# Statistics of two sequences in one instruction, and y of four more units normalised on VectorE

## The chip, the cores and the metric

The kernel runs on one core of a Trainium2 chip. A core has five engines that run their own instruction streams and meet through semaphores: TensorE (PE in the profile; its weight loads are PEld), VectorE (DVE), ScalarE (ACT), GpSimd (POOL) and SyncE (SP), which here issues most transfers. The metric is device time in microseconds of one execution; smaller is better.

## The reference, cut to what matters

Two blocks of linear attention, conditioned on a vector for each sequence, follow each other. The input x has 32 sequences of 128 positions with 128 features. One block:

```python
xn = layernorm(x) * scale + bias            # over the 128 features of each position
q, k, v = xn @ Wq + bq, xn @ Wk + bk, xn @ Wv + bv
k, v = masked(k), masked(v)                 # by position
q = softmax(q, within each head)            # 16 heads in block 0, 8 in block 1
k = softmax(k, over the positions)
attn = einsum('bhse,bhsd->bhed', k, v)
y = einsum('bhtd,bhed->bhte', q, attn)
h = layernorm(y) * (1 + film_scale) + film_shift    # again over the 128 features
x = x + silu(h) @ W_out + b_out
```

Each layernorm needs a mean and a variance for every position, so two sets of statistics for each sequence in each block: those of x and those of y.

## The kernel before

Positions lie on the 128 partitions, features along the free axis. The work is cut into 18 units of two or four sequences: units 0 to 8 are block 0 (2, 2, then seven of 4), units 9 to 17 block 1 (seven of 4, then 2, 2). All of a unit's data stay on the chip. A unit passes through some thirty steps on four engines, and most tiles have two buffers, so about two units are under way at each step.

The order of the steps on each engine is written out by hand at the end of the engine's block, as a long row of calls such as `y_scale(3); y_sums_of(3); attn_of(4)`. Each engine takes its row strictly in order. Each step first waits for the counters of the steps that it depends on (`wait(dve, "qrsum", u + 1)`), and its last instruction raises its own counter. `ELSEWHERE` lists which units' steps run on another engine than usual, so that waits look at the right counter.

The steps that the change touches are these.

- Statistics of x. DVE makes them in two halves, `x_sums_a` and `x_sums_b` (line 472): one `bn_stats` for each sequence over its 128 features, which leaves six numbers, three for the elements at even places (count, mean, sum of squared differences) and three for those at odd places. `x_stat_of` (line 488) joins the two halves of each sequence with one `bn_aggr` into mean and variance. ACT's `x_adjust` (lines 661 and 662) adds the epsilon and turns the sign of the mean; POOL raises the variance to the power -1/2 (`x_rstd_of`, line 316) and normalises (`x_norm`, line 325).
- y. PE's `y_of` leaves y unscaled in PSUM, DVE takes the reciprocal of the softmax sums (`q_rsum_of`) and multiplies (`y_scale`, line 576), which writes `y_sb`, [128, 512], one sequence behind the other. `y_sums_of` (line 586) and `y_stat_of` (line 594) are the same two steps of statistics. ACT's `y_adjust` (or DVE's `y_adjust_dve`, line 495, for units 16 and 17), POOL's power (`y_rstd_of`, line 333) and POOL's `y_norm` (line 342) follow. For units 16 and 17 DVE does the normalisation itself (`y_norm_dve`, line 504). PE's `y_transposes` (line 949) waits for it.
- POOL also normalises k in most units (`k_norm`, line 351) and makes constant tables in the first part of the program (`heads`, `spreads`, `out_bias`, `mask_parts_1`).

Around them DVE runs, for every unit, `x_low`, `attn_of`, `k_max`, `q_max`, `silu` (tile h_t, two inputs in SBUF), `k_rsum_of` and `residual`.

## Time and profile before

| what | value |
|---|---|
| time, median of 3 runs | 139.39 us (139.23 to 139.45) |
| the profiled execution: time | 139.38 us |
| its span on the core | 137.4 us |
| busy: PE, PEld | 128.4, 108.5 us |
| busy: DVE, ACT, POOL | 122.3, 111.3, 118.0 us |
| instructions: DVE, ACT, POOL | 454, 413, 240 |
| granted clock of PE, mean | 0.996 |

The span is the time between the first and the last record on the core; the rest of the time lies around it. Busy times are the time in which at least one instruction of the engine is recorded. Records of neighbours overlap a little, so what an instruction takes of its engine is better read from its start to the next start than from its own duration. Ends of matmuls are modelled, so PE's busy time says little. Transfers matter in the first 20 us (x comes in) and the last 30 (results go out).

### The profile page before, as it was taken

To read this page: it belongs to the slowest core of one execution; us is meant where nothing else is said; L and a number is where in the kernel's file an instruction comes from. 1 tells how busy PE (TensorE), PEld (TensorE's weight loads), DVE (VectorE), ACT (ScalarE), POOL (GpSimd) and SP (SyncE) were. 2 spreads that over 40 slices of the span, in tenths; PEclk is the share of its full clock that TensorE was granted. 3 is DMA by queue.
4 is the path that set the end of the run, shared out by engine and by line. 5 is a ranking of instruction groups with operands and counts; after the bars stand their busy time and mean duration, and the time that the engine had idled before them with its cause. 6 is when DMAs were issued, how large, how long until landed. Compare 5 with 4: busy or idle time off the path is not lost.

```text
span 137.4 us, 4101 instructions
## 1 busy us (share of the span) xinstructions
PE 128.4 (93%) x1147; PEld 108.5 (79%) x1147; DVE 122.3 (89%) x454; ACT 111.3 (81%) x413; POOL 118.0 (86%) x240
## 2 busy tenths in 40 slices
PE   6899999999999999999799999999999999989762
PEld 2557797678988798889598889779798989988531
DVE  3889987989999999999979998989999799899951
ACT  3248663999798999979769999999999999896830
POOL 7899995889999999999999999999987899878110
PEclk9999999999999999999999999999999999999998
DMA  3699300000000000000000000000001002111333
GB/s 112 178 290 324 86 5 0 5 0 0 5 2 5 0 2 0 5 0 2 0 5 2 2 5 0 2 0 0 5 25 54 5 0 79 58 56 46 100 115 92
DMA packets 9768, 5.74 MB, mean 42 GB/s; under 512 B 476, under 2 KB 9618, under 8 KB 9746
## 3 DMA queue, kind: packets, MB, share of 16 engines
q1 hardware_dynamic: 9666, 5.46, 13.5%
q8 instruction: 9, 0.15, 0.4%
q14 instruction: 13, 0.11, 0.3%
q10 hardware_dynamic: 80, 0.03, 0.1%
HBM read 3.39 MB, written 2.10 MB: 40 GB/s over the span
## 4 chain that ended last, share of the span: by engine, by line
POOL 58%; issue 16%; PE 13%; DVE 4%; ACT 3%; DMA 2%; POOLq 1%; ACTq 1%
POOL yn L342 18%; POOL xn L325 14%; POOL y_rstd L333 10%; POOL ekn_t L351 9%; POOL x_rstd L316 6%; DMA mask_i<-in_mask_dram 2%; PE b_kv L928 1%; PE b_out L831 1%; PE b_xt L841 1%; ACT ek_t L717 1%; PE b_y L941 1%; POOLq L40 1%; DVE x_sums L472 1%; PE b_out L802 1%; PE b_v L949 1%
## 5 line engine op out<-in xcount | busy, mean ns | idle before, releaser
L325 POOL TENSOR_SCALAR xn<-xs,x_adj,x_rstd 128x128 f32<-128x128 f32 x64 | 29.5, 472 | 1.0
L342 POOL TENSOR_SCALAR yn<-y_sb,y_adj,y_rstd 128x128 f32<-128x128 f32 x60 | 28.6, 488 | 1.0
L707 ACT ACTIVATE u_t<-b_v,film_b,film_a 128x128 f32<-128x128 f32 x64 | 24.6, 478 | 3.6 <-PE b_v L949 3.2
L717 ACT ACTIVATE ek_t<-b_k,k_nmax 128x128 f32<-128x128 f32 x64 | 22.9, 386 | 0.4 <-DVE k_nmax L540 0.3
L333 POOL TENSOR_TENSOR y_rstd<-y_adj,neg_half 128x4 f32<-128x4 f32 (+1 forms) x18 | 17.7, 982 | 5.7 <-DVE y_adj L495 3.7
L941 PE MATMUL b_y<-attn,eq_t 128*128 128x144 f32 (+1 forms) x128 | 19.0, 289 | 0.5 <-DVE attn L525 0.4
L351 POOL TENSOR_SCALAR ekn_t<-ek_t,k_rsum 128x128 f32<-128x128 f32 x48 | 16.9, 367 | 2.5 <-DVE k_rsum L562 2.4
L966 PEld LDWEIGHTS b_out<-w_raw,h_t 128*128 128x128 f32 x128 | 16.7, 191 | 1.5 <-DVE h_t L554 0.9
L966 PE MATMUL b_out<-w_raw,h_t 128*128 128x128 f32 x128 | 17.4, 276 | 0.5 <-DVE h_t L554 0.3
L316 POOL TENSOR_TENSOR x_rstd<-x_adj,neg_half 128x4 f32<-128x4 f32 (+1 forms) x18 | 16.9, 940 | 0.9 <-ACT x_adj L662 0.9
L941 PEld LDWEIGHTS b_y<-attn,eq_t 128*128 128x128 f32 x128 | 16.5, 190 | 1.0 <-DVE attn L525 0.6
L472 DVE BATCH_NORM_STATS2 x_sums<-xs 128x6 f32<-128x128 f32 x64 | 14.7, 272 | 1.6 <-DMA xs<-in_x_dram 1.5
L717 ACT ACTIVATION_READ_ACCUMULATOR ek_t<-b_k,k_nmax 128x1 f32 x64 | 14.3, 225 | 0.0
L586 DVE BATCH_NORM_STATS2 y_sums<-y_sb 128x6 f32<-128x128 f32 x64 | 14.0, 278 | 0.2
L525 DVE TENSOR_TENSOR attn<-b_kv,same_head 128x512 f32<-128x512 f32 (+1 forms) x18 | 11.1, 619 | 2.6 <-PE b_kv L928 2.5
L601 DVE TENSOR_TENSOR xs<-b_out,xs 128x512 f32<-128x512 f32 (+1 forms) x18 | 11.1, 616 | 1.8 <-PE b_out L966 1.6
L697 ACT ACTIVATE eq_t<-b_q 128x512 f32<-128x512 f32 (+1 forms) x18 | 10.4, 580 | 2.6 <-PE b_q L892 2.6
L692 ACT ACTIVATE xh_t<-b_xt 128x512 f16<-128x512 f32 (+1 forms) x18 | 10.4, 579 | 2.5 <-PE b_xt L841 2.4
L540 DVE TENSOR_REDUCE k_nmax<-b_k 128x4 f32<-128x512 f32 (+1 forms) x18 | 11.1, 615 | 1.4 <-PE b_k L862 1.4
L514 DVE SCALAR_TENSOR_TENSOR xl_t<-b_xt,xh_t 128x512 f16<-128x512 f32 (+1 forms) x18 | 11.2, 620 | 0.8 <-ACT xh_t L692 0.6
L554 DVE SCALAR_TENSOR_TENSOR h_t<-tanh_t,u_t 128x512 f32<-128x512 f32 (+1 forms) x18 | 11.8, 654 | 0.1
L547 DVE TENSOR_REDUCE q_nmax<-b_q 128x64 f16<-128x512 f32 (+3 forms) x18 | 11.1, 615 | 0.7 <-PE b_q L872 0.7
(134 smaller groups left out, 373.9 us busy)
## 6 DMA issues: line engine op xcount, KB each, us to landing
xs<-in_x_dram SPq DMA_DIRECT2D x7, 256.0 KB, 4.0
out_dram<-xs SPq DMA_DIRECT2D x7, 256.0 KB, 2.3
w_emb<-in_emb_w_dram SPq DMA_DIRECT2D x1, 512.0 KB, 6.0
w_raw<-in_weights_dram SPq DMA_DIRECT2D x2, 192.0 KB, 4.6
xs<-in_x_dram SPq DMA_DIRECT2D x2, 128.0 KB, 2.3
out_dram<-xs SPq DMA_DIRECT2D x2, 128.0 KB, 1.8
out_bias_rep<-in_vectors_dram SPq DMA_DIRECT2D x1, 128.0 KB, 6.3
w_raw<-in_weights_dram SPq DMA_DIRECT2D x2, 64.0 KB, 5.5
```

The costliest lines, as they stand in the source:

```text
L316: nc.gpsimd.tensor_tensor(x_rstd[p][:, 0:n], x_adj[p][:, 1, 0:n], neg_half[:, 0:n], ALU.pow).then_inc(S["xrstd"], 1)
L325: last = nc.gpsimd.tensor_scalar(xn[p][:, i, :], slots(u)[:, i, :], x_adj[u % XS][:, 0, i:i + 1], x_rstd[u % XS][:, i:i + 1], ALU.add, ALU ...
L333: nc.gpsimd.tensor_tensor(y_rstd[p][:, 0:n], y_adj[p][:, 1, 0:n], neg_half[:, 0:n], ALU.pow).then_inc(S["yrstd"], 1)
L342: last = nc.gpsimd.tensor_scalar(yn[u % DEEP][:, i, :], y_sb[p][:, one(i)], y_adj[p][:, 0, i:i + 1], y_rstd[p][:, i:i + 1], ALU.add, ALU.mult)
L351: last = nc.gpsimd.tensor_scalar(ekn_t[p][:, one(i)], ek_t[p][:, one(i)], k_rsum[p][:, i:i + 1], 1.0, ALU.mult, ALU.mult)
L472: ins = nc.vector.bn_stats(x_sums[u % XS][:, i, :], slots(u)[:, i, :])
L554: nc.vector.scalar_tensor_tensor(out=wide(h_t[p], u), in0=wide(tanh_t[p], u), scalar=1.0, in1=wide(u_t[p], u), op0=ALU.add, op1=ALU.mult). ...
L586: last = nc.vector.bn_stats(y_sums[u % 2][:, i, :], y_sb[u % 2][:, one(i)])
L707: last = nc.scalar.activation(u_t[u % 2][:, one(i)], b_z[:, one(i)], ACT.Identity, bias=film_b[:, col:col + 1], scale=film_a[:, col:col + 1])
L717: last = nc.scalar.activation(ek_t[p][:, one(i)], b_k[:, one(i)], ACT.Exp, bias=k_nmax[p][:, i:i + 1], accum_out=k_sum[p][:, i:i + 1])
L941: last = mm(b_y[:, i, 0:w], eq_t[p][:, one(i)], attn[l][p][:, i, :], start=True, stop=True)
L966: last = mm(b_out[:, one(i)], h_t[p][:, one(i)], w_raw[:, l, O], start=False, stop=(i == n - 1))
```

## The change

Three things change, and the rows of calls on every engine are written in another order.

First, statistics. One `bn_stats` now reads two sequences with their elements in turn: an element of the first, the same element of the second, and so on. What the instruction keeps for even places then belongs to the first sequence, and what it keeps for odd places to the second. So one instruction over 256 elements gives the statistics of two sequences, and the `bn_aggr` that joined even and odd places falls away. The third number is the sum of squared differences, so the steps that add the epsilon also multiply by 1/128. For x the two sequences lie 512 bytes apart in `xs`, and the access pattern (`pair`) goes back and forth between them.

Second, y is written with two sequences' elements in turn (`in_turn`), so that its statistics read 256 elements in a row. `y_scale` writes each sequence at a step of two elements, in one instruction for two sequences (before: one for the whole unit), and the normalisation, on POOL or DVE, reads each sequence at a step of two.

Third, `y_norm` of units 3, 6, 9 and 12 moves from POOL to DVE (`y_norm_dve`). Their power stays on POOL, their adjustment on ACT.

```diff
-ELSEWHERE = {"yadj": {"dve": (16, 17)}, "z": {"dve": (16, 17)}, "ekn": {"act": (3, 6, 10, 13)}}
+ELSEWHERE = {"yadj": {"dve": (16, 17)}, "z": {"dve": (3, 6, 9, 12, 16, 17)}, "ekn": {"act": (3, 6, 10, 13)}}
...
+        def pair(ap, i):
+            return ap[:, i:i + 2, :].rearrange("p s d -> p d s")
+        def in_turn(ap):
+            return ap.rearrange("p (g d s) -> p g s d", d=128, s=2)
+        def pair_stat(stat, i):
+            return flat(stat[:, i:i + 2, :])
...
-                    last = nc.gpsimd.tensor_scalar(yn[u % DEEP][:, i, :], y_sb[p][:, one(i)], y_adj[p][:, 0, i:i + 1],
+                    last = nc.gpsimd.tensor_scalar(yn[u % DEEP][:, i, :], in_turn(y_sb[p][:, :])[:, i // 2, i % 2], y_adj[p][:, 0, i:i + 1],
...
-                for i in which:
-                    ins = nc.vector.bn_stats(x_sums[u % XS][:, i, :], slots(u)[:, i, :])
...
-                for i in range(UNITS[u][2]):
-                    last = nc.vector.bn_aggr(x_stat[u % XS][:, i, :], x_sums[u % XS][:, i, :])
-                last.then_inc(S["xstat"], 1)
+                for i in firsts:
+                    last = nc.vector.bn_stats(pair_stat(x_stat[u % XS], i), pair(slots(u), i))
+                return last
+            def x_stat_a(u):
+                x_stat_of(u, range(0, UNITS[u][2] - 2, 2))
+            def x_stat_b(u):
+                x_stat_of(u, (UNITS[u][2] - 2,)).then_inc(S["xstat"], 1)
...
-                nc.vector.tensor_scalar(y_adj[p][:, 1, 0:n], y_stat[p][:, 0:n, 1], EPS, 1.0, ALU.add, ALU.mult
+                nc.vector.tensor_scalar(y_adj[p][:, 1, 0:n], y_stat[p][:, 0:n, 2], 1.0 / D, EPS, ALU.mult, ALU.add
...
-                    last = nc.vector.tensor_scalar(yn[u % DEEP][:, i, :], y_sb[p][:, one(i)], y_stat[p][:, i, 0:1],
+                    last = nc.vector.tensor_scalar(yn[u % DEEP][:, i, :], in_turn(y_sb[p][:, :])[:, i // 2, i % 2], y_stat[p][:, i, 1:2],
...
-                nc.vector.tensor_tensor(
-                    wide(y_sb[p], u).rearrange("t (b h e) -> t b h e", b=n, h=h),
-                    b_y[:, 0:n, 0:128].rearrange("t b (h e) -> t b h e", h=h),
...
+                for i in range(0, n, 2):
+                    last = nc.vector.tensor_tensor(
+                        in_turn(y_sb[p][:, :])[:, i // 2].rearrange("t b (h e) -> t b h e", h=h),
+                        b_y[:, i:i + 2, 0:128].rearrange("t b (h e) -> t b h e", h=h),
...
-                for i in range(UNITS[u][2]):
-                    last = nc.vector.bn_stats(y_sums[u % 2][:, i, :], y_sb[u % 2][:, one(i)])
-                last.then_inc(S["ysums"], 1)
...
-                for i in range(UNITS[u][2]):
-                    last = nc.vector.bn_aggr(y_stat[u % 2][:, i, :], y_sums[u % 2][:, i, :])
+                for i in range(0, UNITS[u][2], 2):
+                    last = nc.vector.bn_stats(pair_stat(y_stat[u % 2], i), y_sb[u % 2][:, i * 128:i * 128 + 256])
...
-                nc.scalar.activation(adj[:, 1, 0:n], stat[:, 0:n, 1], ACT.Copy, bias=EPS)
-                nc.scalar.activation(adj[:, 0, 0:n], stat[:, 0:n, 0], ACT.Copy, scale=-1.0).then_inc(S[name + "adj"], 1)
+                nc.scalar.activation(adj[:, 1, 0:n], stat[:, 0:n, 2], ACT.Copy, bias=EPS, scale=1.0 / D)
+                nc.scalar.activation(adj[:, 0, 0:n], stat[:, 0:n, 1], ACT.Copy, scale=-1.0).then_inc(S[name + "adj"], 1)
...
-            y_scale(3); y_sums_of(3); attn_of(4); k_rsum_of(5); residual(1); q_max(6); y_stat_of(3); x_sums_a(9)
...
+            y_scale(4); residual(1); y_stat_of(4); y_norm_dve(3); x_low(7); k_rsum_of(6); x_stat_a(9); attn_of(5)
...
```

The order is shown at three places. In these rows "x2" or "x4" counts equal instructions in a row; the names are the tiles, written before "<-", read behind it.

DVE before, from the reciprocal of unit 4's softmax sums to its statistics of y (the rows at lines 472 and 488 are the statistics of x of unit 9):

```order
L568 RECIPROCAL q_rsum<-b_y 128x64
L472 BN_STATS x_sums<-xs 128x6 x2
L488 BN_AGGR x_stat<-x_sums 128x2 x4
L576 TENSOR_TENSOR y_sb<-b_y,q_rsum 128x512
L514 SCALAR_TENSOR_TENSOR xl_t<-b_xt,xh_t 128x512
L554 SCALAR_TENSOR_TENSOR h_t<-tanh_t,u_t 128x512
L562 RECIPROCAL k_rsum<-k_sum 128x4
L586 BN_STATS y_sums<-y_sb 128x6 x4
L594 BN_AGGR y_stat<-y_sums 128x2 x4
```

DVE in the changed kernel, from the same reciprocal; the row at line 508 is the normalisation of unit 3:

```order
L572 RECIPROCAL q_rsum<-b_y 128x64
L581 TENSOR_TENSOR y_sb<-b_y,q_rsum 128x2x128 x2
L599 TENSOR_TENSOR xs<-b_out,xs 128x256
L592 BN_STATS y_stat<-y_sb 128x6 x2
L508 TENSOR_SCALAR yn<-y_sb,y_stat,y_rstd 128x128 x4
L518 SCALAR_TENSOR_TENSOR xl_t<-b_xt,xh_t 128x512
L566 RECIPROCAL k_rsum<-k_sum 128x4
```

The aggregates are gone, y is scaled by two instructions, and between the statistics of y of unit 4 and the low half of x of unit 7 (xl_t) stand four new instructions that wait for POOL's power of unit 3.

POOL before, from the power of x of unit 8 (x_rstd) to the power of y of unit 4 (y_rstd):

```order
L316 TENSOR_TENSOR x_rstd<-x_adj,neg_half 128x4
L333 TENSOR_TENSOR y_rstd<-y_adj,neg_half 128x4
L325 TENSOR_SCALAR xn<-xs,x_adj,x_rstd 128x128 x4
L342 TENSOR_SCALAR yn<-y_sb,y_adj,y_rstd 128x128 x4
L316 TENSOR_TENSOR x_rstd<-x_adj,neg_half 128x4
L333 TENSOR_TENSOR y_rstd<-y_adj,neg_half 128x4
```

POOL in the changed kernel, between the same two steps:

```order
L328 TENSOR_TENSOR x_rstd<-x_adj,neg_half 128x4
L345 TENSOR_TENSOR y_rstd<-y_adj,neg_half 128x4
L337 TENSOR_SCALAR xn<-xs,x_adj,x_rstd 128x128 x4
L305 CAST ob<-out_bias_rep 128x128
L306 TENSOR_TENSOR ob<-out_bias_rep,ob 64x128
L315 TENSOR_SCALAR mrest<-mask_f 96x128
L316 CAST mask_stack<-mrest 96x128
L317 TENSOR_TENSOR mrest<-mrest,mask_stack 96x128
L318 CAST mpart<-mrest 96x128
L319 COPY mask_stack<-mpart 32x128
L320 TENSOR_TENSOR mask_stack<-mrest,mpart 32x128
L345 TENSOR_TENSOR y_rstd<-y_adj,neg_half 128x4
```

Of unit 3 only the power is left (the first y_rstd); its four normalisations (L342 above) are gone, the power of x of unit 9 comes after these rows, and the bias and mask tables of block 1 (ob, mrest, mask_stack) now stand here, which before came earlier.

DVE before, at the end of the program, from the scaling of y of unit 17 to its normalisation:

```order
L576 TENSOR_TENSOR y_sb<-b_y,q_rsum 128x256
L586 BN_STATS y_sums<-y_sb 128x6 x2
L601 TENSOR_TENSOR xs<-b_out,xs 128x512
L594 BN_AGGR y_stat<-y_sums 128x2 x2
L554 SCALAR_TENSOR_TENSOR h_t<-tanh_t,u_t 128x512
L495 TENSOR_SCALAR y_adj<-y_stat 128x2
L554 SCALAR_TENSOR_TENSOR h_t<-tanh_t,u_t 128x256
L504 TENSOR_SCALAR yn<-y_sb,y_stat,y_rstd 128x128 x2
```

DVE in the changed kernel, the same stretch:

```order
L581 TENSOR_TENSOR y_sb<-b_y,q_rsum 128x2x128
L592 BN_STATS y_stat<-y_sb 128x6
L599 TENSOR_TENSOR xs<-b_out,xs 128x512
L499 TENSOR_SCALAR y_adj<-y_stat 128x2
L558 SCALAR_TENSOR_TENSOR h_t<-tanh_t,u_t 128x512
L558 SCALAR_TENSOR_TENSOR h_t<-tanh_t,u_t 128x256
L508 TENSOR_SCALAR yn<-y_sb,y_stat,y_rstd 128x128 x2
```

One statistics instruction stands for four instructions, and the adjustment of unit 17 (y_adj) now comes ahead of both h_t instead of between them.

## Rows read from the trace of the kernel before

**Rows 1.** Page: busy us, share and instructions; chain that ended last, by engine
```profile
PE 128.4 (93%) x1147; PEld 108.5 (79%) x1147; DVE 122.3 (89%) x454; ACT 111.3 (81%) x413; POOL 118.0 (86%) x240
...
POOL 58%; issue 16%; PE 13%; DVE 4%; ACT 3%; DMA 2%; POOLq 1%; ACTq 1%
```

**Rows 2.** Busy us by stretch: PE, PEld, DVE, ACT, POOL, then clock, DMA, GB/s
```profile
8.00:30.00 22.00, 21.58 (x188) 16.48 (x187) 19.18 (x84) 15.57 (x66) 19.14 (x45) 1.00 0.31 94
30.00:60.00 30.00, 30.00 (x292) 26.43 (x290) 29.35 (x104) 27.91 (x105) 29.23 (x56) 1.00 0.01 2
60.00:90.00 30.00, 29.16 (x277) 25.49 (x277) 28.52 (x105) 26.58 (x100) 29.56 (x57) 1.00 0.01 2
90.00:120.00 30.00, 29.68 (x291) 26.86 (x290) 27.50 (x94) 28.94 (x114) 27.34 (x55) 1.00 0.08 24
```

**Rows 3.** Timeline, DVE, 25 to 49 us: start, us, line, operation, out<-in
```profile
25.56 0.36 DVE L488 BATCH_NORM_AGGREGATE x_stat<-x_sums 128x2 f32<-128x6 f32 x4
25.85 0.83 DVE L472 BATCH_NORM_STATS2 x_sums<-xs 128x6 f32<-128x128 f32 x4
26.60 0.67 DVE L514 SCALAR_TENSOR_TENSOR xl_t<-b_xt,xh_t 128x512 f16<-128x512 f32 x1
...
45.25 0.66 DVE L576 TENSOR_TENSOR y_sb<-b_y,q_rsum 128x512 f32<-128x512 f32 x1
45.82 0.68 DVE L514 SCALAR_TENSOR_TENSOR xl_t<-b_xt,xh_t 128x512 f16<-128x512 f32 x1
46.42 0.68 DVE L554 SCALAR_TENSOR_TENSOR h_t<-tanh_t,u_t 128x512 f32<-128x512 f32 x1
...
47.13 0.86 DVE L586 BATCH_NORM_STATS2 y_sums<-y_sb 128x6 f32<-128x128 f32 x4
48.02 0.38 DVE L594 BATCH_NORM_AGGREGATE y_stat<-y_sums 128x2 f32<-128x6 f32 x4
48.31 0.66 DVE L525 TENSOR_TENSOR attn<-b_kv,same_head 128x512 f32<-128x512 f32 x1
```

**Rows 4.** Groups by line and form, DVE: count, busy us, mean ns of one, idle before
```profile
L472 DVE BATCH_NORM_STATS2 x_sums<-xs 128x6 f32<-128x128 f32 x64 | 14.7, 272 | 1.6 <-DMA xs<-in_x_dram 1.5
...
L576 DVE TENSOR_TENSOR y_sb<-b_y,q_rsum 128x512 f32<-128x512 f32 x14 | 9.5, 681 | 0.2
...
L576 DVE TENSOR_TENSOR y_sb<-b_y,q_rsum 128x256 f32<-128x256 f32 x4 | 1.7, 416 | 0.1
...
L504 DVE TENSOR_SCALAR yn<-y_sb,y_stat,y_rstd 128x128 f32<-128x128 f32 x4 | 1.2, 341 | 0.6 <-POOL y_rstd L333 0.6
...
L388 DVE TENSOR_REDUCE pick<-ident 128x32 bf16<-128x128 f32 x1 | 0.4, 352 | 0.0
```

**Rows 5.** Timeline, POOL, 45 to 50 us
```profile
45.86 2.26 POOL L325 TENSOR_SCALAR xn<-xs,x_adj,x_rstd 128x128 f32<-128x128 f32 x4
48.10 1.73 POOL L342 TENSOR_SCALAR yn<-y_sb,y_adj,y_rstd 128x128 f32<-128x128 f32 x4
```

**Rows 6.** Timeline, DVE and then POOL, 4 to 5 us
```profile
4.11 0.66 DVE L419 TENSOR_SCALAR mask_stack<-mask_i 32x128 bf16<-32x128 int32 x1 [0.23 <-DMA mask_i<-in_mask_dram]
4.70 0.23 DVE L421 TENSOR_SCALAR valid_raw<-mask_i 32x128 f32<-32x128 int32 x1
...
4.09 0.61 POOL L272 TENSOR_SCALAR_AFFINE_SELECT spread<-spread 128x512 f16<-128x512 f16 x1
```

**Rows 7.** Groups by line and form, POOL: the power of y
```profile
L333 POOL TENSOR_TENSOR y_rstd<-y_adj,neg_half 128x4 f32<-128x4 f32 x14 | 14.7, 1048 | 0.2
```

**Rows 8.** Timeline, DVE and then POOL, 128 to 131 us
```profile
128.20 0.49 DVE L586 BATCH_NORM_STATS2 y_sums<-y_sb 128x6 f32<-128x128 f32 x2
128.60 0.67 DVE L601 TENSOR_TENSOR xs<-b_out,xs 128x512 f32<-128x512 f32 x1
...
129.92 0.16 DVE L495 TENSOR_SCALAR y_adj<-y_stat 128x2 f32<-128x2 f32 x1
...
130.16 0.88 POOL L333 TENSOR_TENSOR y_rstd<-y_adj,neg_half 128x2 f32<-128x2 f32 x1 [3.48 <-DVE y_adj L495]
```

219 lines of the change are left out of this document (100 added, 119 removed).

## The prediction

> **What bounds the kernel now.** I read the chain of work that ended last first. POOL makes up 58% of it [rows 1], so for most of the program the end is set by what POOL does, one instruction after another. Next I read the busy times by stage [rows 2]; what counts there is what each engine has left of 30 us. From 30 to 60 us POOL is idle for 0.77 us and DVE for 0.65; from 60 to 90 POOL for 0.44, DVE for 1.48 and ACT for 3.42; from 90 to 120 ACT is the fullest, with 1.06 left against 2.66 on POOL and 2.50 on DVE. ACT has 2.09 left from 30 to 60. PE shows 30.00 of 30 in the first of these stages, but ends of matmuls are modelled; its weight loads take 26.43 there, and the change gives PE no instruction and takes none. So three engines stand within some per cent of full, and work taken from one pays only until the next is full. The sum below is therefore made stage by stage. The profiled execution took 139.38 us, 0.01 from the median; its span was 137.4, so 1.98 us lie around the span and stay.
>
> **The statistics of y.** A unit of four sequences has four statistics instructions and four aggregates. From the start of the first at 47.13 to the next instruction at 48.31 that is 1.18 us of DVE [rows 3]. Afterwards it is two instructions over 256 elements. The one in the trace over 256 elements records 416 ns and the 512-element form 681 [rows 4], of which 0.57 us lie between its start and the next start (45.25 to 45.82, [rows 3]); by the same overlap of 0.11, 256 elements hold DVE for 0.31, and I take 0.32. So 0.64 for 1.18: 0.54 saved, in 64 sequences, 16 times: **8.6 us off DVE**.
>
> **The statistics of x.** Four aggregates take 0.29 (25.56 to 25.85) and four statistics 0.75 (25.85 to 26.60) [rows 3]; 0.64 stand in their place, 16 times 0.40: 6.4 us off, if reading two sequences in turn, 512 bytes apart, costs nothing. The nearest row is the reduction that makes pick, which reads 128 elements at steps of 128 bytes and records 352 ns against 272 for 128 in a row [rows 4]: 80 ns in 128, 0.16 us for 256, and 32 instructions make 5.1. The lower end is nothing. The upper end is a second pass over the elements: 416 less 272 is 144 ns for 128 more, 0.29 per instruction, 9.2 in all. Pick is another operation with more outputs, so I take half of its row, 2.6: **3.8 us off DVE**, between 6.4 off and 2.8 more. The Trainium skill speaks against this part: its page SBUF — State Buffer, section Door 1: The DMA port swizzle, says that accesses which leave a 16-byte line each time are slower. Pick's 80 ns agree in sign; the page has no price.
>
> **Scaling y in two.** For 14 units one instruction over 512 elements becomes two over 256. By start to start that is 0.05 more each, by records 2 x 416 - 681 = 151 ns, so 0.7 to 2.1; I take **1.4 us more**. Writing at steps of 8 bytes has no row; between nothing and pick's 80 ns for each of 64 sequences, 5.1, I take nothing, since 8 bytes are much nearer to a row without gaps than to 128.
>
> **Normalising y of units 3, 6, 9 and 12 on DVE.** POOL loses 16 instructions. Four of them without disturbance take 1.73 us there [rows 5], so 16 x 0.433 = 6.9 off POOL. On DVE the same operation records 341 ns in the units that already have it, and holds it for 0.25, if it overlaps as the statistics do (272 ns recorded, 0.75 / 4 = 0.19 from start to start) [rows 3, 4]: 16 times makes 4.0. But those run in the last two units, when POOL has hardly anything left to do. Two places show that the engines can hold each other up: DVE's mask instruction took 0.66 us and ended within 0.07 us of the POOL instruction beside it (4.09 + 0.61), where the next of its size took 0.23 [rows 6]; and POOL's four instructions at 45.86 took 2.26 instead of 1.73, with DVE's h_t at 46.42 in their middle [rows 3, 5]. So a normalisation may wait for a whole POOL instruction, 0.66 - 0.23 = 0.43, which makes 0.68 and 10.9 in all. DVE comes on average in the middle of a POOL instruction, so I take 0.46 each: **7.4 us more on DVE**, 1.85 for each of the four units, between 4.0 and 10.9. POOL in turn waits while DVE has its turn, 0 to 0.25 each; with 0.14 that is 2.2, and **POOL keeps 4.7 of its 6.9**, 1.18 for each of the four. The Trainium skill (SBUF — State Buffer, Who interferes with whom) has the rule: a copy or a multiplication by scalars on VectorE within SBUF can take the port pair that it shares with GpSimd, and whoever comes second waits for the whole instruction. The pair of instructions above agrees, and (b) below is this rule at its full price.
>
> POOL still reads y for 44 instructions, now at steps of 8 bytes. No row has a POOL read with steps. I take nothing; the other end is a rival below.
>
> **Moves and waits.** The new instructions on DVE wait for POOL's y_rstd. Behind the first of them DVE holds the low half of x of unit 7, for which PE's products of q, k and v wait. I cost that at nothing, because DVE has the statistics of y of unit 4 in front of it; without that cover it is about one y_rstd, 1.05 us [rows 7], four times. ACT's adjustments keep their number, and the factor 1/128 goes into an instruction that is there. The set-up tables on POOL change places, none is added; POOL is idle for 2.86 us from 8 to 30 [rows 2], which covers an instruction or two, so nothing.
>
> **The tail.** For the last unit the statistics start at 128.20, the residual of unit 14 at 128.60, y_adj at 129.92, and POOL's power follows at 130.16 [rows 8]. Now the statistics take about 0.4 still (wait included), the residual the usual 0.59, and y_adj stands right behind it: 129.2 for 129.92. In front of the last normalisation the two h_t still stand, ending before the power does. **0.7 to 0.8 us off the end**; I take 0.8.
>
> **The sum by stage.** DVE without the normalisations loses 8.6 + 3.8 - 1.4 = 11.0 us, 0.69 a unit of four; 16 such units in the 123 us from 8 to 131 are 3.9 in 30 us, so 2.7 a stage. The normalisations lie three units, some 23 us, apart, so I spread them as 1.5, 1.5 and 1 units over the three stages: DVE gets 2.8, 2.8 and 1.85 back. Its room, idle and relief together, is 0.55, 1.4 and 3.3. POOL's relief is 1.8, 1.8 and 1.2. ACT's room is 2.09, 3.42 and 1.06. The smallest in each: 0.55 (DVE), 1.4 (DVE), 1.06 (ACT), together 3.0. With the tail 3.8: 139.38 - 3.8 = **135.6 us**.
>
> **Rivals.** (a) Strides are free and the normalisations meet no POOL instruction. DVE then loses 14.3 / 16 = 0.9 a unit, 3.5 a stage, and gets 1.5 back; POOL's relief is 2.6, 2.6, 1.7. Now ACT decides the first and third stage: 2.09 + 2.6 + 1.06 + 0.8 = 6.5, **132.8 us**. For it: the 341 ns of [rows 4]; against it: pick, and a POOL that is busy for 29.23 of 30 us.
>
> (b) Slower: DVE becomes the bound by the normalisations. Each meets a whole POOL instruction (0.68) and each block also waits for y_rstd (1.0), 3.7 a unit. DVE's work in the first stage is then 1.5 x 3.7 - 2.7 = 2.9 more, against 0.65 idle: 2.2 longer; in the second 2.9 against 1.48: 1.4; the third absorbs its 1.0; the tail gives 0.8: **142.2 us**. It decides from 1.5p - 2.7 = 0.65, that is p = 2.2 us a unit, and I forecast 1.85, so it isn't far. For it: the 0.66 us of [rows 6]; against it: while POOL works on a power, a normalisation need not wait for much.
>
> (c) Slower by POOL's reads at 8 bytes. If each of 44 takes longer by the share of the upper end above (144 in 272 ns, 53% of 0.433: 0.23), POOL gets 10.1 for the 4.7 it lost, 5.4 more, 1.8 a stage; its idle time of 0.77, 0.44 and 2.66 leaves 1.0, 1.4 and nothing, and the tail gives 0.8: **141.0 us**. It decides from 4.7 / 44 = 0.107 us an instruction. The Trainium skill (GPSIMD Engine Reference, Performance pitfalls for Q7 kernels) has such a step in price, but puts it at more than 8 bytes. 8 is just on the near side of it, so by that page the price is nothing, as I took it; no run here shows it yet.
>
> (d) Only half arrives: POOL's relief turns into waits for y of units that another engine now makes, and the middle gives 1.0 instead of 3.0: with the tail **137.6 us**, 136.9 to 139.1.
>
> (e) Both balance, within 0.2%.
>
> **How the numbers follow.** The forecast (134.4 to 136.9) gets 0.38, (a) 0.16, (d) 0.20, (b) 0.13, (c) 0.06, (e) 0.07. Faster by more than 0.2%, which is about what a measurement of this kernel can tell from no change, is the forecast with (a) and (d): 0.74; the same 0.07; slower 0.19. The range reaches from 132.6, a little under (a), to 140.0, into the nearer part of (b) and (c), and leaves out about 0.16.
>
> **What will show it.** In the profile after: DVE busy some 3 to 4 us under the 122.3 of before [rows 1], with statistics of y near 416 ns; statistics of x near 490, where 416 would mean a free stride and 700 a doubled one; normalisations on DVE in the middle near 0.55 us recorded, with 341 meaning no hold-up and over 0.75 rival (b); POOL's normalisation of y at 0.43 us spacing, not 0.65; the power of the last unit 0.8 us closer to its statistics; and from 90 to 120 us an ACT that is idle for well under 1 us. If ACT is idle for over 2 us there, or if DVE waits for y_rstd in the middle, the sum by stage is wrong.

## The result and the profile after

The changed kernel takes 138.24 us, the median of six runs (137.30 to 138.81), against 139.42 us of the kernel before (138.75 to 139.95, six runs). The ratio is 0.9919, with a 95% interval of 0.9891 to 0.9946. So it is faster, by 1.2 us, where 3.8 were forecast. The time lies inside the range and nearest to rival (d), but less than a third of the gain arrived, and the prediction of 135.6 us was wrong.

The profiled execution took 137.63 us with a span of 135.1, so 2.53 us lie around the span, where it was 1.98 before. The page shows the busy time and the number of instructions of each engine, and the chain that ended last; it answers to [rows 1].

```profile
PE 127.6 (94%) x1143; PEld 108.7 (80%) x1143; DVE 117.2 (87%) x292; ACT 111.7 (83%) x413; POOL 111.6 (83%) x224
...
PE 88%; DVE 3%; DMA 3%; issue 2%; SPq 1%; ACT 1%; DVEq 0%
```

DVE is busy for 5.1 us less and POOL for 6.4 us less. The chain has changed its owner: POOL made up 58% of it, and now PE makes up 88%. PE has four instructions fewer, 1143 for 1147. That small number matters below.

Busy time by stretch answers to [rows 2] (PE, PEld, DVE, ACT, POOL, clock, DMA, GB/s):

```profile
8.00:30.00 22.00, 21.48 (x191) 17.43 (x192) 19.16 (x54) 16.22 (x66) 20.47 (x42) 1.00 0.31 93
30.00:60.00 30.00, 30.00 (x286) 26.35 (x285) 27.55 (x63) 26.79 (x99) 27.25 (x58) 1.00 0.01 2
60.00:90.00 30.00, 29.73 (x285) 26.18 (x284) 28.01 (x66) 28.61 (x107) 27.77 (x55) 1.00 0.01 2
90.00:120.00 30.00, 29.94 (x294) 27.03 (x293) 27.11 (x66) 29.21 (x114) 24.20 (x47) 1.00 0.07 19
```

DVE and POOL have 2 to 6 us to spare in every stage of 30 us, ACT 0.8 to 3.2. PE has 0.00, 0.27 and 0.06. The ends of matmuls are modelled, so their starts have to be looked at. This is a piece of PE's timeline (start, us, line, operation, out<-in):

```profile
52.36 1.11 PE L921 MATMUL b_kv<-ek,v_sb 128*128 128x128 f32 x8
53.40 0.63 PE L942 MATMUL b_v<-ident,yn 128*128 128x128 f32 x4
53.86 0.38 PE L849 MATMUL b_k<-xh_t,w_hi 128*128 128x512 f16 x1
54.08 0.38 PE L850 MATMUL b_k<-xh_t,w_lo 128*128 128x512 f16 x1
54.29 0.39 PE L852 MATMUL b_k<-mask_stack,pick 128*128 128x128 bf16 x4
```

In this piece the products of 512 columns start 0.21 to 0.22 us apart, and the others follow with hardly a gap. Weight loads were busy for 26.35 of the 30 us of this stage, which would leave PE 3.65. The Trainium skill (Perfetto Trace Analysis, Identifying the Most-Contended Engine) judges TensorE's headroom by that share, next to the share of its peak arithmetic, and not by the matmuls' busy time. Neither of the two readings settles it here: the kernel before has nearly the same 30.00 and 26.43 in this stage [rows 2], and the experiments below find room for 3.5 us more on PE there, while here 2.25 of 3.5 us more reach the span.

The groups on DVE by form answer to [rows 4] (count, busy us, mean ns of one, idle before):

```profile
L486 DVE BATCH_NORM_STATS2 x_stat<-xs 128x6 f32<-128x256 f32 x32 | 13.2, 421 | 2.1 <-DMA xs<-in_x_dram 1.9
...
L581 DVE TENSOR_TENSOR y_sb<-b_y,q_rsum 128x256 f32<-128x256 f32 x32 | 12.2, 420 | 0.5
L592 DVE BATCH_NORM_STATS2 y_stat<-y_sb 128x6 f32<-128x256 f32 x32 | 12.1, 417 | 0.1
L508 DVE TENSOR_SCALAR yn<-y_sb,y_stat,y_rstd 128x128 f32<-128x128 f32 x20 | 5.8, 351 | 0.1
```

The statistics of x, which go back and forth over 512 bytes, take 421 ns and those of y, from elements in a row, 417. So that stride costs next to nothing, and so does the write at steps of 8 bytes (420 ns, where the same size took 416 without steps). The normalisations on DVE take 351 ns against 341 before. That is a mean of twenty, sixteen of them in the middle beside a busy POOL. In one unit, at 64.92 us, the four took 1.35 us, in the three others 1.02 to 1.16. So they hardly wait for POOL's instructions.

POOL's normalisations in the last part of the program are where the gain can be seen. First the kernel before, then the changed one, both POOL's timeline:

```profile
114.71 2.26 POOL L342 TENSOR_SCALAR yn<-y_sb,y_adj,y_rstd 128x128 f32<-128x128 f32 x4
...
119.21 1.73 POOL L342 TENSOR_SCALAR yn<-y_sb,y_adj,y_rstd 128x128 f32<-128x128 f32 x4
...
123.62 2.15 POOL L342 TENSOR_SCALAR yn<-y_sb,y_adj,y_rstd 128x128 f32<-128x128 f32 x4
125.99 0.70 POOL L333 TENSOR_TENSOR y_rstd<-y_adj,neg_half 128x2 f32<-128x2 f32 x1 [0.22 <-DVE y_adj L495]
```

```profile
113.02 1.74 POOL L354 TENSOR_SCALAR yn<-y_sb,y_adj,y_rstd 128x128 f32<-128x128 f32 x4
...
116.59 2.26 POOL L354 TENSOR_SCALAR yn<-y_sb,y_adj,y_rstd 128x128 f32<-128x128 f32 x4
...
120.86 2.71 POOL L354 TENSOR_SCALAR yn<-y_sb,y_adj,y_rstd 128x128 f32<-128x128 f32 x4
123.87 0.69 POOL L345 TENSOR_TENSOR y_rstd<-y_adj,neg_half 128x2 f32<-128x2 f32 x1 [0.30 <-DVE y_adj L499]
127.57 1.07 POOL L345 TENSOR_TENSOR y_rstd<-y_adj,neg_half 128x2 f32<-128x2 f32 x1 [3.00 <-DVE y_adj L499]
```

They belong to units 13, 14 and 15. The first of them stands 1.7 us earlier than before, the power of unit 16 2.1 us and that of unit 17 2.6 us (127.57 for 130.16 of [rows 8]). Reads at steps of 8 bytes cost POOL next to nothing: four take 1.74 us undisturbed, for 1.73 in [rows 5]. The mean of all 60 is 491 ns with steps in the order of the kernel before (a run below), for 488 in that kernel itself.

At the end, DVE's timeline answers to [rows 8]:

```profile
126.36 0.43 DVE L592 BATCH_NORM_STATS2 y_stat<-y_sb 128x6 f32<-128x256 f32 x1
...
127.33 0.16 DVE L499 TENSOR_SCALAR y_adj<-y_stat 128x2 f32<-128x2 f32 x1
127.40 1.26 DVE L558 SCALAR_TENSOR_TENSOR h_t<-tanh_t,u_t 128x512 f32<-128x512 f32 x2
128.67 0.60 DVE L508 TENSOR_SCALAR yn<-y_sb,y_stat,y_rstd 128x128 f32<-128x128 f32 x2
```

The power follows the statistics by 1.21 us (126.36 to 127.57) and followed them by 1.96 before, the forecast 0.75. From the statistics to the end of the span it is 8.74 us for 9.20, so 0.46 arrives. The power now takes 1.07 us, for 0.88 in [rows 8], and ends 0.03 us ahead of the normalisation.

### The profile page after: what moved, and what is told of

It reads as the page before. It is cut to its first block, busy times and chain, and to the rows that moved or that the text cites. A ratio compares the mean times of both kernels' runs of the same rounds, so it can differ in the third digit from the quotient of the medians.

```text
span 135.1 us, 3935 instructions
## 1 busy us (share of the span) xinstructions
PE 127.6 (94%) x1143; PEld 108.7 (80%) x1143; DVE 117.2 (87%) x292; ACT 111.7 (83%) x413; POOL 111.6 (83%) x224
## 4 chain that ended last, share of the span: by engine, by line
PE 88%; DVE 3%; DMA 3%; issue 2%; SPq 1%; ACT 1%; DVEq 0%
PE b_y L934 12%; PE b_kv L921 11%; PE b_out L959 10%; PE b_v L942 6%; PE b_xt L834 5%; PE b_kv L911 5%; PE b_q L865 3%; PE b_q L881 3%; PE b_v L897 3%; PE b_v L899 3%; PE b_q L885 3%; PE b_k L852 3%; PE b_v L898 3%; PE b_k L849 3%; DMA xs<-in_x_dram 3%; PE b_q L883 3%
## 5 line engine op out<-in xcount | busy, mean ns | idle before, releaser
L337 POOL TENSOR_SCALAR xn<-xs,x_adj,x_rstd 128x128 f32<-128x128 f32 x64 | 28.1, 452 | 1.2
L354 POOL TENSOR_SCALAR yn<-y_sb,y_adj,y_rstd 128x128 f32<-128x128 f32 x44 | 21.6, 503 | 1.1
L363 POOL TENSOR_SCALAR ekn_t<-ek_t,k_rsum 128x128 f32<-128x128 f32 x48 | 17.6, 382 | 2.8 <-DVE k_rsum L566 2.4
L486 DVE BATCH_NORM_STATS2 x_stat<-xs 128x6 f32<-128x256 f32 x32 | 13.2, 421 | 2.1 <-DMA xs<-in_x_dram 1.9
L544 DVE TENSOR_REDUCE k_nmax<-b_k 128x4 f32<-128x512 f32 (+1 forms) x18 | 11.3, 627 | 2.1 <-PE b_k L855 1.8
L685 ACT ACTIVATE xh_t<-b_xt 128x512 f16<-128x512 f32 (+1 forms) x18 | 10.1, 564 | 3.0 <-PE b_v L899 1.7
L581 DVE TENSOR_TENSOR y_sb<-b_y,q_rsum 128x256 f32<-128x256 f32 x32 | 12.2, 420 | 0.5
L592 DVE BATCH_NORM_STATS2 y_stat<-y_sb 128x6 f32<-128x256 f32 x32 | 12.1, 417 | 0.1
```

The source lines that it names most:

```text
L337: last = nc.gpsimd.tensor_scalar(xn[p][:, i, :], slots(u)[:, i, :], x_adj[u % XS][:, 0, i:i + 1], x_rstd[u % XS][:, i:i + 1], ALU.add, ALU ...
L354: last = nc.gpsimd.tensor_scalar(yn[u % DEEP][:, i, :], in_turn(y_sb[p][:, :])[:, i // 2, i % 2], y_adj[p][:, 0, i:i + 1], y_rstd[p][:, i: ...
L363: last = nc.gpsimd.tensor_scalar(ekn_t[p][:, one(i)], ek_t[p][:, one(i)], k_rsum[p][:, i:i + 1], 1.0, ALU.mult, ALU.mult)
L486: last = nc.vector.bn_stats(pair_stat(x_stat[u % XS], i), pair(slots(u), i))
L581: last = nc.vector.tensor_tensor(in_turn(y_sb[p][:, :])[:, i // 2].rearrange("t b (h e) -> t b h e", h=h), b_y[:, i:i + 2, 0:128].rearrang ...
```

## The experiments

Ratios are to runs of the kernel before on the same chip, with a 95% interval. The time of the kernel before lies between 139.1 and 140.0 us on these chips, so only ratios are compared between them. In most executions 1.7 to 1.9 us lie around the span. In the six of the first comparison of the changed kernel it is 2.4 to 2.7. Where it is another number, it is given.

**Is PE the bound now, and was it before?** These two leave out one of PE's products for q in each unit, the one with the low half of the weights (3.5 us of PE's time), in the kernel before and in the changed one.

```diff
-                mm(ps, w_lo[:, l, Q], wide(xh_t[p], u), start=False, stop=False)
```

Of the kernel before:

> The kernel before, with one of PE's four groups of products for q left out (the low half of the weights times the high half of x), so q is a little less exact. PE's next start comes 0.216 us after that product of 512 columns: 14 x 0.216 + 4 x 0.108 = 3.5 us less for PE, nothing less for any other engine. Theory 1 (from 8 to 120 us PE works without a gap in both kernels, and it sets the end): faster by 2.5 to 3.5 us, about 136.4. Theory 2 (POOL sets the end of the kernel before, as its chain of waits said, and in the changed kernel the relief is lost to new waits for ACT): 139.4, at most 0.4 less.

Of the changed kernel:

> The changed kernel with the same product for q left out. Theory 1: faster than the changed kernel by 3.0 to 3.5 us, about 135.0, and by more than the kernel before gains from it, since POOL and DVE have more room. Theory 2: about 138, since POOL's waits for ACT stay as they are.

Measured: 0.9941 (0.9921 to 0.9961) for the kernel before, and 0.9762 (0.9730 to 0.9793) for the changed one, 135.80 us. The median span of the changed kernel falls from 135.8 to 134.05 us, that of the kernel before from 137.4 to 136.6. So of the 2.4 us that the changed kernel gains 1.75 lie in its span; the rest is that 1.7 to 1.8 us lie around it here.

The next two leave out the products with the low half of the weights for k and v too, 10.4 us of PE in all.

```diff
-                mm(ps, w_lo[:, l, K], wide(xh_t[p], u), start=False, stop=False)
...
-                    mm(b_v[:, one(i)], xh_t[p][:, one(i)], w_lo[:, l, V], start=False, stop=False)
```

> The kernel before without PE's products with the low halves of the weights, for q, k and v (results a little less exact): 3 x 3.5 = 10.4 us less for PE alone. Theory 3 (in the kernel before POOL and PE stand level, so that either alone is worth little; in the changed kernel POOL is out of the way and PE alone sets the pace): POOL stays where it is, so little beyond the 0.8 us that the first of the three products gave, 137.2 to 138.4. Theory 1 (PE alone sets the pace of both): 130 to 133.

> The changed kernel without the same products for q, k and v. Theory 3: the pace is PE's until ACT, with 0.8 us idle of 30 from 90 to 120 us, or POOL stops it: 131.5 to 134.5, so that the change is worth 4 to 6 us where PE is lighter, against 1.2 as it is. Rival 4 (the changed order has waits of its own, of POOL for ACT above all, that hold back what POOL and DVE were given): no more than the 2.4 us of the first product, 135 to 136.

Measured: 0.9951 (0.9931 to 0.9970) for the kernel before, no more than the first product gave, and 0.9637 (0.9615 to 0.9659) for the changed one, 134.06 us. The chains, first of the kernel before, then of the changed one, both without these products:

```profile
POOL 63%; issue 17%; PE 7%; ACT 4%; DVE 3%; DMA 2%; POOLq 1%; ACTq 1%
```

```profile
PE 63%; ACT 13%; issue 9%; DVE 7%; DMA 3%; POOL 1%; SPq 1%; ACTq 0%; DVEq 0%; POOLq 0%
```

Ten microseconds less on PE are worth 0.7 us where POOL is the bound, and about 4 us, 3.5 of them in the span, after the change has lightened POOL. Between the two kernels without these products the change is worth 0.9637 / 0.9951 = 0.968, so 4.4 us.

Then more work for PE: the product of ones with the output bias is made twice for each unit, 3.5 us in all.

```diff
                 mm(by_seq(wide(b_out, u)), sixty_fourth[:, :], ob[:, l].unsqueeze(1).broadcast_to([128, n, 128]),
-                   start=True, stop=False)
+                   start=True, stop=True)
+                mm(by_seq(wide(b_out, u)), sixty_fourth[:, :], ob[:, l].unsqueeze(1).broadcast_to([128, n, 128]),
+                   start=True, stop=False)
```

Of the changed kernel:

> The changed kernel with the product that puts the output bias into PSUM made twice in each unit (the second overwrites the first, the result is the same): 14 x 0.216 + 4 x 0.108 = 3.5 us more for PE alone. Theory 3: nearly all of it arrives, 2.8 to 3.6 us slower, 141.0 to 141.9. Rival 4: half of it or less, since PE would wait anyway.

Of the kernel before:

> The kernel before with PE's product of ones with the output bias made twice for each unit, as was done to the changed kernel (there 3.5 us more of PE made 1.6 to 2.0 us of time). Theory (PE and POOL stand level in the kernel before, PE with some 2 us of room between 30 and 120 us, and POOL in front): 3.5 us less the room, so 0.8 to 2 us more: 140.0 to 141.2 us, and the share of PE in the chain of waits rises from 13% to over 40%. Rival (POOL alone bounds it, PE has room): within 0.4 us of the kernel before, 139.0 to 139.8 us, chain on POOL as it was. A second rival, PE alone bounds it: 1.8 us or more and a chain of PE above 80%.

Measured: 1.0067 (1.0041 to 1.0094) for the changed kernel, 139.86 us, with a median span of 138.05 for 135.8. For the kernel before 0.9997 (0.9972 to 1.0021), span 138.1 for 138.2, and its chain stays on POOL:

```profile
POOL 58%; issue 16%; PE 15%; DVE 4%; DMA 2%; POOLq 1%; ACT 1%; ACTq 1%
```

So in the changed kernel 3.5 us of PE, more or less, move the span by some 2 us either way. The expectation of 2.8 to 3.6 us was too much. Gaps near the end take up a part: from 120 to 132 us PE is idle for 0.7 us with the additional work and for 1.8 without it. In the kernel before 3.5 us more move nothing. My theory that PE and POOL stood level there was wrong; POOL was the bound and PE had room for these 3.5 us, although [rows 2] give it 30.00 of 30 from 30 to 60 us.

**Each part alone.** First the changed kernel with y of units 3, 6, 9 and 12 normalised on POOL again, behind the power of each unit, in the changed order.

```diff
-ELSEWHERE = {"yadj": {"dve": (16, 17)}, "z": {"dve": (3, 6, 9, 12, 16, 17)}, "ekn": {"act": (3, 6, 10, 13)}}
+ELSEWHERE = {"yadj": {"dve": (16, 17)}, "z": {"dve": (16, 17)}, "ekn": {"act": (3, 6, 10, 13)}}
```

> The changed kernel with the normalisation of y of units 3, 6, 9 and 12 back on POOL, right behind its power; POOL has 16 x 0.433 = 6.9 us more, DVE 16 x 0.26 = 4 us less. Theory 1: PE has the same work, so at most 1 us slower, where a late y makes PE wait. Theory 2: POOL sets the pace, slower by 3 to 6 us, 141 to 144.

Measured: 1.0208 (1.0172 to 1.0243), 141.82 us. POOL is busy for 118.8 us again and shares the chain with PE (37% and 42%). In this order the four normalisations on DVE are worth 3.6 us of the time and 4.3 of the median span (140.1 for 135.8 us).

Then the statistics by pairs alone, with the rows of calls of the kernel before, in which only the calls of the statistics are joined. Here and below a stretch of such a row is shown on one line, wherever the kernel breaks it.

```diff
-            y_scale(3); y_sums_of(3); attn_of(4); k_rsum_of(5); residual(1); q_max(6); y_stat_of(3); x_sums_a(9)
+            y_scale(3); y_stat_of(3); attn_of(4); k_rsum_of(5); residual(1); q_max(6); x_stat_a(9)
```

> The kernel before in its own order of calls on every engine, with the statistics alone made from two sequences at once (y written in turn, the aggregates gone); nothing else moves. DVE loses some 13 us of 122, POOL nothing. Theory 1: PE's gaps from 30 to 120 us are 2.3 us in the kernel before and most of them aren't DVE's, so 0.3 to 1.2 us faster, 138.2 to 139.1. Theory 2: POOL is unchanged, so within 0.4 of 139.4 but for the 0.8 at the tail.

Measured: 0.9995 (0.9960 to 1.0030), 139.36 us. DVE is busy for 112.8 us, 9.5 us less than before. The median span does fall, to 136.55 from 137.4, but 2.0 to 3.3 us lie around it in place of 1.7 to 1.8. So the relief of DVE alone is worth 0.9 us of the span at most, and nothing in the time.

Then the four normalisations on DVE alone: the changed kernel in its own order with the statistics of before. The diff shows those of y; those of x and the layout of y are put back as well.

```diff
-                for i in range(0, UNITS[u][2], 2):
-                    last = nc.vector.bn_stats(pair_stat(y_stat[u % 2], i), y_sb[u % 2][:, i * 128:i * 128 + 256])
+                for i in range(UNITS[u][2]):
+                    last = nc.vector.bn_stats(y_sums[u % 2][:, i, :], y_sb[u % 2][:, one(i)])
...
+                for i in range(UNITS[u][2]):
+                    last = nc.vector.bn_aggr(y_stat[u % 2][:, i, :], y_sums[u % 2][:, i, :])
```

> The changed kernel in its own order, with y of units 3, 6, 9 and 12 still normalised on DVE, but with the statistics of before: one instruction for each sequence and one aggregate for each, y written one sequence behind the other. So it is the move to DVE without the relief that was to pay for it. Theory (PE bounds the changed kernel, DVE had room for about one of the two): DVE gets some 9.5 us of busy time more than the 117.2 of the changed kernel, near 126, which fills it from 30 to 90 us (27.6 and 28.0 of 30 there, and 2.5 to 3 us come on top of each), so the time should be 139 to 140.5 us, no faster than the kernel before, and the chain goes through DVE. Rival (the relief of DVE was worth nothing in the changed order either, as it was worth nothing in the old one): 137.6 to 138.6 us, as the changed kernel, with the chain still on PE.

Measured: 1.0258 (1.0221 to 1.0294), 143.63 us, with 1.75 to 2.6 us around the span. Busy time by stretch:

```profile
30.00:60.00 30.00, 29.60 (x280) 25.44 (x279) 28.80 (x95) 26.41 (x100) 27.06 (x58) 1.00 0.01 2
60.00:90.00 30.00, 28.78 (x275) 25.06 (x273) 29.28 (x104) 26.64 (x97) 26.60 (x50) 1.00 0.01 2
90.00:120.00 30.00, 29.29 (x276) 25.47 (x275) 28.16 (x99) 28.29 (x110) 23.39 (x44) 1.00 0.04 10
```

The direction is as the theory said, the size is larger than the 139 to 140.5 us that it gave. DVE is the fullest but PE from 60 to 90 us, and has 38% of the chain. In the orders that were run neither part pays alone: the statistics make the room on DVE that the normalisations need, and only the normalisations relieve POOL. The order of the calls was made for both, so a part of these 143.6 us may be an order that doesn't fit.

**The order.** Both parts in the order of the kernel before, with DVE's normalisation of each of the four units behind the statistics of y of the next unit:

```diff
-            y_scale(4); x_low(7); silu(2); k_rsum_of(6); y_sums_of(4); y_stat_of(4); attn_of(5)
+            y_scale(4); x_low(7); silu(2); k_rsum_of(6); y_stat_of(4); y_norm_dve(3); attn_of(5)
```

> All three parts of the change in the old order of calls: statistics of two sequences at once, y in turn, and y of units 3, 6, 9 and 12 normalised on DVE, each right behind the statistics of y of the unit that follows; no other call moves. Theory 3: POOL has its 6.9 us less, PE is the bound as in the changed kernel, so 138.0 to 138.8. If the new order of calls is what brought the 1.2 us, or what cost the rest of the forecast, this kernel shows it: over 139.2 in the first case, under 137.4 in the second.

Measured: 1.0441 (1.0407 to 1.0475), 145.33 us, far from what I expected. Its longest waits (engine, line, tile, what it waited for: us in total, times, longest):

```profile
PEld b_v L951 <- DVE yn L508: 7.7, 4, 2.6
ACT u_t L709 <- PE b_v L951: 7.3, 6, 3.0
```

PE comes to its transposes of y of these four units up to 2.6 us before DVE has made it, and all of PE's row stands behind them. So the normalisation was put some 2.6 us sooner, ahead of the scaling of the next unit:

```diff
-            y_scale(4); x_low(7); silu(2); k_rsum_of(6); y_stat_of(4); y_norm_dve(3); attn_of(5)
+            y_norm_dve(3); y_scale(4); x_low(7); silu(2); k_rsum_of(6); y_stat_of(4); attn_of(5)
```

> The parts of the change in the order of the kernel before, as in the earlier run that took 145.3 us, but with DVE's four normalisations of units 3, 6, 9 and 12 one step sooner: ahead of the scaling of y of the next unit instead of behind its statistics, some 2.6 us earlier. In the earlier run PE waited for those normalisations for 7.7 us at its transposes of y. Theory (the loss there was PE's fixed order, which comes to these transposes too early, and not DVE's or POOL's time): PE's wait for yn of line 508 falls from 7.7 to under 2 us and the time to 138.5 to 141 us. Rival (the loss lay in the waits for POOL's power or in hold-ups between DVE and POOL, which an earlier place does not mend): DVE then waits for y_rstd for 1 us or more at each place, and the time stays at 143 us or more.

Measured: 1.0021 (0.9995 to 1.0048), 140.30 us. The wait of PE's weight loads falls from 7.7 to 2.0 us, that of its products from 6.8 to 1.3, nearly as the theory said:

```profile
PE b_v L951 <- DVE yn L508: 1.3, 3, 0.7
```

So most of the loss was PE's row. DVE now waits for POOL's power for 1.6 us in all, in three places, so the rival is there too, but small. The parts of the change in the order of before, at either of these two places, give no gain; the new rows of calls on all engines are a part of the change, not its packing. Other places in the old order, and the new order with none of the parts, were not run.

**The four products that went missing.** PE's count fell by four. They are `turn(1)`, products of a constant with itself whose result nobody reads, which the kernel before has at the start of PE's row. PE's timeline there, first of the kernel before, then of the changed kernel in its first and in a second profiled execution:

```profile
9.73 0.54 PE L786 MATMUL b_y<-sixty_fourth 128*128 128x512 f16 x1
10.10 0.27 PE L856 MATMUL b_k<-xh_t,w_hi 128*128 128x256 f16 x1
10.21 0.27 PE L857 MATMUL b_k<-xh_t,w_lo 128*128 128x256 f16 x1
10.32 0.28 PE L859 MATMUL b_k<-mask_stack,pick 128*128 128x128 bf16 x2
```

```profile
8.86 0.42 PE L849 MATMUL b_k<-xh_t,w_hi 128*128 128x256 f16 x1
9.07 0.42 PE L850 MATMUL b_k<-xh_t,w_lo 128*128 128x256 f16 x1
9.29 0.42 PE L852 MATMUL b_k<-mask_stack,pick 128*128 128x128 bf16 x2
```

```profile
13.51 0.42 PE L850 MATMUL b_k<-xh_t,w_lo 128*128 128x256 f16 x1
13.72 0.40 PE L852 MATMUL b_k<-mask_stack,pick 128*128 128x128 bf16 x2
13.94 0.29 PE L855 MATMUL b_k<-xl_t,w_hi 128*128 128x256 f16 x1
14.06 0.22 PE L897 MATMUL b_v<-w_hi,xh_t 128*128 128x128 f16 x1
```

256 columns take 0.11 us from start to start in the kernel before from 10.1 us on, which is the 2.4 GHz level of TensorE's clock, and 0.21 us in the changed one, the 1.2 GHz level. The granted clock reads 1.00 in all these stretches, so only the starts show it. In the first execution of the changed kernel the quick spacing begins at 12.5 us, in the second at 13.9, and in the five kernels above that were made from it, one execution each, between 12.4 and 14.8. It isn't a fixed time with these products either: in the run with more work for PE in the kernel before, whose first products are the same, the slow spacing lasts until 11.3 us. Ahead of the quick spacing PE had stood idle for 0.19 us before 6.50 and for 0.51 us before 8.12, where the kernel before has its first two of these products. The test puts them back:

```diff
-            turn(4); vector_transpose(); fold_bias(0); fold_shift(0, QK); x_transposes(0); fold_shift(0, VV)
-            q_rough(0); x_transposes(1); k_of(0); q_max_transpose(0); q_of(0); v_of(0); x_transposes(2); q_rough(1)
+            turn(4); vector_transpose(); fold_bias(0); fold_shift(0, QK); turn(1); x_transposes(0); fold_shift(0, VV)
+            turn(2); q_rough(0); x_transposes(1); turn(1); k_of(0); q_max_transpose(0); q_of(0); v_of(0); x_transposes(2); q_rough(1)
```

> The changed kernel with the four products of nothing (turn, 512 columns each, line 779) put back at the start of PE's row, where the kernel before has them: one behind the first fold, two ahead of the first rough product of q, one ahead of the first k. Theory (PE lost its quick rate at the start because it was left with nothing to do there, and since PE bounds the program from 12 us on, that loss reaches the end): the products of k, q and v of unit 0 should stand at 0.11 us spacing instead of 0.21, which takes about 1.5 us off the stretch from 8.9 to 11.9, less up to 0.9 us for the four products themselves; so 0.5 to 1.2 us less than the changed kernel, a ratio of 0.983 to 0.988 to the kernel before. Rival (in the start the other engines set the pace, PE catches up anyway): within 0.3 us of the changed kernel, ratio 0.990 to 0.994, though the spacing is short.

Measured: 0.9767 (0.9740 to 0.9795), 136.87 us. The spacing is quick from 11.3 us on. Yet in this one execution unit 0 is no sooner than in the first of the changed kernel: DVE's residual of unit 0 starts at 31.38 us for 31.32. The four products take time themselves, which can explain that. This was not on the chip of the first comparison, so both were run again on one chip:

> The changed kernel unaltered, on the same chip as the next run. If the four products of nothing carry 1 us or more to the end (theory of the earlier run), it stands at 0.988 to 0.996 of the kernel before, as first measured. If they carry nothing (rival, for which speak the equal starts at 15 us and the equal spans of the two traces), it stands within 0.3% of the next run, and the two ratios measured apart differ by the chips.

> The changed kernel with the four products of nothing put back at the start, as in after_turns, on the same chip as the unaltered changed kernel. Theory: 0.8 to 2 us (0.6 to 1.5%) less than that one. Rival: within 0.3% of it.

Measured: the changed kernel 138.94 us, 0.9919 (0.9890 to 0.9948), and with the four products 136.59 us, 0.9757 (0.9729 to 0.9785). The difference is 2.35 us, more than the 0.8 to 2 that I expected. Of these, 1.5 lie in the span (medians 136.35 and 134.85 us). With the products the spacing was quick from 9.8 us on here. DVE's residual (line 599) of unit 0 and that of unit 17 show how it is carried, first in the changed kernel, then with the four products:

```profile
32.36 0.41 DVE L599 TENSOR_TENSOR xs<-b_out,xs 128x256 f32<-128x256 f32 x1
...
133.63 0.42 DVE L599 TENSOR_TENSOR xs<-b_out,xs 128x256 f32<-128x256 f32 x1 [0.80 <-PE b_out L959]
```

```profile
31.05 0.41 DVE L599 TENSOR_TENSOR xs<-b_out,xs 128x256 f32<-128x256 f32 x1
...
132.34 0.42 DVE L599 TENSOR_TENSOR xs<-b_out,xs 128x256 f32<-128x256 f32 x1 [0.80 <-PE b_out L959]
```

A lag of 1.3 us at unit 0 is still 1.3 us at the last unit, as is to be expected where PE has hardly a gap to catch up in. In all four traces of these two kernels 101.1 to 101.3 us lie between these two residuals: what the start loses or wins reaches the end. The other 0.8 lie around the span, which is 2.4 to 2.9 us in every execution of the changed kernel, on both chips, and 1.7 to 1.9 with the four products. The traces don't show what happens there. It isn't the want of the four products alone: the changed kernel with less or more work on PE, or with y back on POOL, has 1.7 to 1.9 us there without them. So it is the 1.5 us of the span that the products are shown to carry.

The other way round, the kernel before without these products:

> The kernel before without those four products. Theory (POOL bounds it, PE has room for 3.5 us): the spacing of the first products of k, q and v becomes 0.21 us, as in the changed kernel, and the time moves by no more than the start passes on to POOL: 0 to 0.7 us slower. Rival (the quick rate does not come from these products): the spacing is short from 10 us on all the same, and the time is the same.

Measured: 1.0011 (0.9991 to 1.0030). Its first products of k and q have the slow spacing from 8.97 to 11.26 us, and the time doesn't change. The same four products are worth nothing where POOL is the bound, and 1.5 us of the span where PE is.

Last, the four products together with the lighter PE:

> The changed kernel with the four products back at the start, and without the products with the low half of the weights for q, k and v, as in the earlier run that took 0.964 of the kernel before (it leaves out that low half, so q, k and v have weights rounded to 16 bits). Theory: PE is no longer the only bound there (its share of the chain was 63%), so a part of what the better start gives arrives: 0.3 to 1 us, a ratio of 0.957 to 0.962. Rival: nothing of it arrives, 0.962 to 0.966.

Measured: 0.9558 (0.9532 to 0.9583), 133.92 us, the fastest of all, with rounded weights. By the ratio the better start is worth 1.1 us here; by the spans (132.15 and 132.3 us, on two chips) nearly nothing. That stays open. Of the kernels that leave nothing out, the changed one with the four products is the fastest: it beats both.

## Why the prediction was wrong

**The step that failed** is that PE has no term in the sum by stage. The prediction set it aside in one sentence, by its weight loads of 26.43 in 30 us and because "the change gives PE no instruction and takes none". The new row of PE leaves out four products; I had compared the rows of the engines that the words of the change name and set PE aside. And PE became the bound: it has 88% of the chain, and 3.5 us of its work, more or less, move the span by some 2 us. So the loss of these products, which costs the kernel before nothing (1.0011), counts here. With them back, the change brings 0.9757 on one chip, which would be 3.4 us of the profiled 139.38, so 136.0: 0.4 from the forecast and inside its own range of 134.4 to 136.9. Without them 2.35 us of that are lost, 1.5 in the span, by the late start of PE. The other 0.8 belong to a second assumption, "1.98 us lie around the span and stay": it became 2.4 to 2.9, and why is open.

Neither of the two signs by which the prediction would have known its sum to be wrong came up (ACT idle for over 2 us from 90 to 120 us, DVE waiting for y_rstd in the middle). The sum was wrong all the same, for neither of them looks at PE.

**That 3.4 us come near the forecast's 3.8 is partly luck**, since two errors of the sum stood against each other.

- The prices on DVE were too high. Statistics of x: 490 ns forecast, 421 measured; the stride has no price, and pick's 352 ns [rows 4] come from something else. The normalisations: 0.55 us forecast, 0.351 measured, so the hold-ups that I read from [rows 5, 6] don't occur in number. The statistics of y (417 for 416), scaling (next to nothing for the write at steps), and POOL's reads (next to nothing) came out as taken. DVE is busy for 5.1 us less, where 3 to 4 were forecast, and POOL for 6.4. By the prices these are the conditions of rival (a), and its sum, 6.5 us, is about what the forecast's own method gives with them. The 5.1 us of busy time are only half of the 10.3 that (a) takes off DVE (14.3 less 4.0), but (a) counts from start to start. By the starts in the trace of the changed kernel (0.34 us for 256 elements, 0.27 for a normalisation) DVE loses about 8 us, an estimate: nearer to (a) than to the forecast's 3.6.
- PE was left out of the sum by stage, because ends of matmuls are modelled and weight loads took 26.43 of 30. By the 30.00, 29.16 and 29.68 of [rows 2] it had 0, 0.84 and 0.32 us idle from 30 to 120 us. That reading would have been too strict, since in the kernel before 3.5 us more work on PE cost nothing. But this room was too little for 6.5. With the products for PE lightened and the four products kept, the change is worth 0.9558 / 0.9951 = 0.960, or 5.5 us, near rival (a). With PE as it is, 3.4 arrive.

**The tail**: the power came 0.75 us closer to its statistics, as worked out; 0.46 of it reached the end. The power itself takes 0.19 us longer and the two h_t end only then; another 0.1 is lost behind the normalisation, which starts 6.4 us ahead of the end of the span for 6.3 before.

**Rivals.** (b) and (c) did not come: DVE's normalisations cost 351 ns and POOL's reads hardly more than before. DVE doesn't wait for y_rstd in the middle in the changed kernel, so the zero for that was right, with the new order; ACT is idle for 0.79 us from 90 to 120 us, under the 1 us that was forecast. (d) came nearest with 137.6, but for another reason: PE waits for DVE's y for 0.2 us in all. POOL does wait longer for ACT than before, 4.2 us for 0.9 at the power of x; with the chain on PE that need not have cost anything, and no run separates it. Three rules of the Trainium skill that the prediction weighed have an answer here. The slower accesses that leave a 16-byte line (the Trainium skill, SBUF — State Buffer, Door 1: The DMA port swizzle) are not seen on DVE at 512 bytes, 421 against 417 ns. The wait for a whole instruction through the shared port pair (the Trainium skill, SBUF — State Buffer, Who interferes with whom) is not seen at its full price: 351 ns on average against 341; whether these normalisations take that pair at all no trace shows. The price that starts beyond steps of 8 bytes on GpSimd (the Trainium skill, GPSIMD Engine Reference, Performance pitfalls for Q7 kernels) is, as the page has it, not there at 8: 1.74 us for 1.73.

**What is not settled**: why more time lies around the span of the changed kernel, why statistics by pairs in the old order have 2.0 to 3.3 us there, and the changed kernel with the old statistics 2.6 in two executions of six. No record lies in that time. And how much of the gain the new order brings by itself was not run.

## What to carry to other kernels

Before a change is costed, compare the number of instructions of every engine, also of those that the change doesn't name, and look for products that only keep an engine busy: the engine that takes over the bound is the one on which their loss counts. When POOL or DVE is relieved, put every engine's room into the sum, PE's too, and settle PE's by giving it some work and taking some away; its busy time understated its room in the kernel before, and its weight loads overstated it in the changed one. Where an effect sits in the first microseconds of a program, take more than one trace of each kernel, since its start differs from execution to execution. Two changes that are worth nothing or less by themselves can pay together, when one makes the room that the other needs, and only in an order of calls that fits both.
